# A gated cross-attention block: first h on ScalarE, x of batch 0 placed in PSUM early, an expert product split around the turned h

**Profiler page.** How to read it: one execution, slowest core, us unless ns; L and a number is a source line. 1 busy time by engine, 2 the same in 40 slices (tenths; PEclk the granted TensorE clock), 3 DMA queues, 4 the chain that set the end, 5 groups by cost and what they waited for, 6 DMA issues and landing times.

```text
span 153.4 us, 2772 instructions
## 1 busy us (share of the span) xinstructions
PE 145.3 (95%) x952; PEld 130.8 (85%) x952; DVE 93.4 (61%) x225; ACT 63.8 (42%) x120; POOL 56.3 (37%) x67
## 2 busy tenths in 40 slices
PE   7799899999999999999999999999999999999960
PEld 7574599999888899998888899998888999988960
DVE  1657877747587798537777897365875613141524
ACT  3368599977421118663103057462011165520000
POOL 1127899999819614400144018000163100000101
PEclk9999999999999999999999999999999999999998
DMA  4999998875100055760000344000000110000102
GB/s 143 261 352 363 339 395 268 230 134 150 46 2 0 9 208 163 262 188 1 0 2 0 120 157 136 0 0 0 0 0 0 73 68 0 0 2 4 68 0 68
DMA packets 14416, 16.16 MB, mean 105 GB/s; under 512 B 1732, under 2 KB 9412, under 8 KB 14404
## 3 DMA queue, kind: packets, MB, share of 16 engines
q1 hardware_dynamic: 13876, 15.49, 31.3%
q0 software_dynamic: 528, 0.52, 2.2%
HBM read 12.34 MB, written 3.15 MB: 101 GB/s over the span
## 4 chain that ended last, share of the span: by engine, by line
PE 90%; DMA 3%; DVE 3%; SPq 1%; issue 1%; DVEq 0%
PE down_bank L453 12%; PE down_bank L451 12%; PE down_bank L452 12%; PE up_bank L453 8%; PE up_bank L452 7%; PE up_bank L451 7%; PE down_bank L492 5%; PE lat_bank L451 4%; PE lat_bank L452 4%; PE lat_bank L453 4%; DMA ctx<-in_ctx_dram 3%; PE tok_bank L458 2%; PE ctx_bank L458 1%; PE ctx_bank L453 1%; PE ctx_bank L452 1%; PE ctx_bank L451 1%
## 5 line engine op out<-in xcount | busy, mean ns | idle before, releaser
L451 PE MATMUL down_bank<-down_hi,act_hi 128*128 128x512 f32 (+1 forms) x72 | 27.9, 388 | 0.0
L451 PE MATMUL up_bank<-hT_hi,up_hi 128*128 128x256 f32 x96 | 27.3, 284 | 0.0
L453 PE MATMUL up_bank<-hT_hi,up_lo 128*128 128x256 f32 x96 | 27.2, 283 | 0.0
L452 PE MATMUL up_bank<-hT_lo,up_hi 128*128 128x256 f32 x96 | 27.2, 283 | 0.0
L453 PE MATMUL down_bank<-down_hi,act_lo 128*128 128x512 f32 (+1 forms) x72 | 26.5, 369 | 0.0
L452 PE MATMUL down_bank<-down_lo,act_hi 128*128 128x512 f32 (+1 forms) x72 | 26.4, 367 | 0.0
L1219 POOL TENSOR_TENSOR rstd_x<-rstd_x,neg_half 128x1 f32<-128x1 f32 x16 | 9.3, 602 | 39.2 <-DVE rstd_x L937 33.2
L1219 POOL TENSOR_TENSOR rstd_y<-rstd_y,neg_half 128x1 f32<-128x1 f32 x8 | 4.4, 548 | 45.7 <-DVE rstd_y L937 39.3
L451 PEld LDWEIGHTS up_bank<-hT_hi,up_hi 128*128 128x128 f32 x96 | 18.4, 191 | 0.2
L452 PEld LDWEIGHTS up_bank<-hT_lo,up_hi 128*128 128x128 f32 x96 | 18.4, 191 | 0.1
L453 PEld LDWEIGHTS up_bank<-hT_hi,up_lo 128*128 128x128 f32 x96 | 18.4, 191 | 0.0
(11 more groups left out here) (163 smaller groups left out, 337.7 us busy)
## 6 DMA issues: line engine op xcount, KB each, us to landing
xs<-in_x_dram SPq DMA_DIRECT2D x8, 256.0 KB, 4.1
ctx<-in_ctx_dram SPq DMA_DIRECT2D x8, 256.0 KB, 3.9
raw<-in_L_ffn_up_w_dram SPq DMA_DIRECT2D x4, 512.0 KB, 8.0
raw<-in_L_ffn_down_w_dram SPq DMA_DIRECT2D x4, 512.0 KB, 5.5
out_dram<-xs SPq DMA_DIRECT2D x7, 256.0 KB, 2.1
raw<-in_L_ffn_fc_w_dram SPq DMA_DIRECT2D x2, 512.0 KB, 7.6
raw<-in_ctx_dram SPq DMA_DIRECT2D x16, 64.0 KB, 3.1
q_scratch<-normed SPq DMA_DIRECT2D x4, 256.0 KB, 2.0
```

Source lines behind the costliest of these rows:

```text
L451: pe.matmul(to, a_hi, b_hi, start=begins, stop=False)
L452: pe.matmul(to, a_hi, b_lo, start=False, stop=False)
L453: mm = pe.matmul(to, a_lo, b_hi, start=False, stop=ends)
```

**Starting point.**

| what | value |
|---|---|
| median of 3 runs | 155.08 us (154.78 to 155.92) |
| profiled execution, its own time | 155.22 us |
| its span in the trace | 153.4 us |
| TensorE busy | 145.3 us, 95% |
| VectorE busy | 93.4 us, 61% |
| ScalarE busy | 63.8 us, 42% |
| GpSimd busy | 56.3 us, 37% |
| TensorE share of the chain that ended last | 90% |

**Computes.**

```python
# x, ctx: (8, 128, 512); up_w (512, 1024); down_w (1024, 512)
# fc1_w (512, 256); expert_w (256, 256); fc2_w (256, 512); gate_w (512, 8)
q = LN(x)
sim = softmax(ctx @ q.T * 128**-0.5, over the ctx rows)
x = x + tanh(g_xattn) * (sim contracted with ctx)
h = LN(x)
shared = relu(h @ up_w)**2 @ down_w
route = sum of the top 2 of h @ gate_w
routed = (h @ fc1_w @ expert_w) * route @ fc2_w
x = x + tanh(g_ffn) * (LN(shared + routed) * ln_gamma + ln_beta)
```

**Modification.**

- `place_x(0)`, which starts the accumulation of x of batch 0, moves from behind `attend(0, 0)` to ahead of the first turn; the bank of the first turned ctx becomes `down_bank[1]`. The warm-up matmuls go from 7 to 5.
- h of batch 0 is made by ScalarE as `rstd * x + shift`, with `shift = -mean * rstd` made by VectorE between the statistics and their aggregation for batch 1. VectorE made it before as `(x - mean) * rstd`.
- The product expert times fc2 of the second half of rows is split by k: k = 0 stays ahead of the first up product, k = 1 goes behind its first part.
- ScalarE's split of `up2` goes behind the turned h, its split of `up3` ahead of the second `out_w_hi`; VectorE's second `out_w_lo` goes behind `make_q(1, 0)`.

```diff
-WARM_UP = 7
+WARM_UP = 5
...
         def turned_ctx_bank(n, b):
 
-            return up_bank[0] if is_first(n) and b else ctx_bank
+            return (down_bank[1], up_bank[0])[b] if is_first(n) else ctx_bank
...
-                mm = pe.matmul(attended_bank(0, b)[:], ident[:], xs[:, b, :], start=b == 1, stop=b == 0)
-                if b == 0:
-                    mm.then_inc(attended, 1)
+                pe.matmul(attended_bank(0, b)[:], ident[:], xs[:, b, :], start=True, stop=False)
...
-                    mm = pe.matmul(attended_bank(n, b)[:], probs[:, b, :], ctx[:, b, :], start=b == 0, stop=b == 1)
-                    if b:
-                        mm.then_inc(attended, 1)
+                    pe.matmul(attended_bank(n, b)[:], probs[:, b, :], ctx[:, b, :], start=False, stop=True
+                              ).then_inc(attended, 1)
...
-            def expert_fc2(c):
+            def expert_fc2(c, k):
...
-                product(out_w_bank[c][:],
-                        [(expertT_hi[:, k, c * P:(c + 1) * P], expertT_lo[:, k, c * P:(c + 1) * P],
-                          fc2_hi[:, k, :], fc2_lo[:, k, :]) for k in range(KL)], True, True
-                        ).then_inc(out_w_made, 1)
+                mm = product(out_w_bank[c][:],
+                             [(expertT_hi[:, k, c * P:(c + 1) * P], expertT_lo[:, k, c * P:(c + 1) * P],
+                               fc2_hi[:, k, :], fc2_lo[:, k, :])], k == 0, k == KL - 1)
+                if k == KL - 1:
+                    mm.then_inc(out_w_made, 1)
...
                 up(g, 0)
                 if is_first(g):
+                    expert_fc2(1, 1)
                     transpose_ctx(n, 0)
...
             pe.wait_ge(ident_ready, 1)
+            place_x(0)
             transpose_ctx(0, 0)
...
             attend(0, 0)
-            place_x(0)
             place_x(1)
             attend(0, 1)
-            expert_fc2(0)
+            expert_fc2(0, 0)
+            expert_fc2(0, 1)
             transpose_h(0, 0)
             for a in range(2):
                 transpose_h_half(a)
-            expert_fc2(1)
+            expert_fc2(1, 0)
             both(0)
...
+            def first_h():
+
+                act.wait_ge(shift_ready, 1)
+                act.wait_ge(qT_made, nth(0, 0))
+                act.activation(normed[:, 0, :], attended_bank(0, 0)[:], ACT.Identity, bias=shift[:], scale=rstd["x1"][:, 0, :]
+                               ).then_inc(h_ready, 1)
...
             split_hi("up1")
-            split_hi("up2")
+            first_h()
             hT_hi_part(0, 0)
             for a in range(2):
                 hT_hi_half(a)
+            split_hi("up2")
             keep_x1(0)
             keep_x1(1)
             out_w_hi_part(0)
+            split_hi("up3")
             out_w_hi_part(1)
-            split_hi("up3")
             split_hi("fc1")
...
+            def first_shift():
+
+                dve.wait_ge(rstd_ready["x1"], nth(0, 0))
+                dve.tensor_scalar(shift[:], moments["x1"][:, 0, 0:1], rstd["x1"][:, 0, :], -1.0, ALU.mult, ALU.mult
+                                  ).then_inc(shift_ready, 1)
...
             def make_h_half(a):
                 dve.wait_ge(rstd_ready["x1"], nth(0, 1))
                 dve.wait_ge(qT_made, nth(0, 1))
+                dve.wait_ge(h_ready, nth(0, 0))
...
                 if is_first(g):
                     make_q(n, 0)
+                    out_w_lo_part(1)
                     ctxT_part(n, 0)
...
             x1_stats(0, 0)
-            x1_stats(0, 1)
-            make_h(0, 0)
+            x1_stats(0, 1, first_shift)
             for a in range(2):
                 make_h_half(a)
             hT_lo_part(0, 0)
             for a in range(2):
                 hT_lo_half(a)
             out_w_lo_part(0)
-            out_w_lo_part(1)
             both(0)
```

More of the change, by code:

```diff
@@ L144, in flamingo_block @@
         rstd = {k: sb(f"rstd_{k}", [P, PAIR, 1]) for k in LNS}
+        shift = sb("shift", [P, 1])
         stats_halves = sb("stats_halves", [P, 2, 6])
@@ L214, in flamingo_block @@
         hT_lo_ready = sem("hT_lo_ready")
+        shift_ready = sem("shift_ready")
         h_half_ready = sem("h_half_ready")
@@ L926, in rest, with layernorm_moments @@
                 dve.tensor_tensor(to, whole, f32(hi), ALU.subtract).then_inc(ready, 1)
-            def layernorm_moments(k, src, g, b):
+            def layernorm_moments(k, src, g, b, between=None):
                 dve.bn_stats(stats[k][:, b, :], src).then_inc(stats_ready[k], 1)
+                if between:
+                    between()
                 wait_apart(dve, stats_ready[k], nth(g, b))
@@ L933, in layernorm_moments, with layernorm_stats @@
                 dve.wait_ge(moments_ready[k], nth(g, b))
-            def layernorm_stats(k, src, g, b):
-                layernorm_moments(k, src, g, b)
+            def first_shift():
+                dve.wait_ge(rstd_ready["x1"], nth(0, 0))
+                dve.tensor_scalar(shift[:], moments["x1"][:, 0, 0:1], rstd["x1"][:, 0, :], -1.0, ALU.mult, ALU.mult
+                                  ).then_inc(shift_ready, 1)
+            def layernorm_stats(k, src, g, b, between=None):
+                layernorm_moments(k, src, g, b, between)
                 dve.tensor_scalar(rstd[k][:, b, :], moments[k][:, b, 1:2], EPS, None, ALU.add
@@ L1017, in add_attended, with x1_stats @@
                 dve.tensor_tensor(at, at, attended_bank(n, b)[:], ALU.add).then_inc(x1_ready, 1)
-            def x1_stats(n, b):
+            def x1_stats(n, b, between=None):
                 if is_first(n):
@@ L1023, in x1_stats @@
                     wait_apart(dve, x1_ready, nth(n, b))
-                layernorm_stats("x1", x1_whole(n, b), n, b)
+                layernorm_stats("x1", x1_whole(n, b), n, b, between)
             def make_h(n, b):
```

**After the run.** New time over old: 1.005, so close to no change.

| | before | after |
|---|---|---|
| median of 22 runs each | 155.13 us (154.54 to 156.04) | 156.03 us (155.03 to 156.55) |
| profiled execution, its own time | 155.22 us | 155.79 us |
| its span | 153.4 us | 154.0 us |
| TensorE busy, 6 to 11 us | 3.76 of 5.00 us | 4.35 of 5.00 us |
| TensorE busy, 16 to 20 us | 3.29 of 4.00 us | 3.79 of 4.00 us |

The ratio is 1.005 with a 95% interval of 1.0032 to 1.0068: the kernel became slower by half a per cent, some 0.8 us. The median lies 0.3 us above the upper end of the forecast range.

The account below looks back on a forecast made before the run. A zigzag between engines bounds the kernel before the first group's up product, TensorE from there on. About 0.25 us gained, 0.2 to 0.4 perhaps given back: 154.95 us expected, practically no change, range 154.3 to 155.7.

Parts of the forecast that it names:

- The lag: Behind the turned h, ScalarE's first relu comes about 1.0 us later, and with it the third act_lo, 32.02 to 33.05.
- The give-back: At the first latent product, which gets its bank near 33.9 instead of 33.5: some 0.2 to 0.4 us may be lost again.
- it should cost nothing there: Ahead of the first turns: the 0.86 us product placing x of batch 0 fits where TensorE later idles 0.96 us.
- The h of batch 0 by ScalarE: Made at about 15.4 to 16.0, so its turn begins near 16.1, not 16.88, and the up product near 18.7.
- The net gain of the front: Up to the up product: 0.95 us earlier minus 0.69 us of fc2 matmuls only moved behind its first part, about 0.25 us.
- Attend of batch 1: In the front: its probs are not ready before about 13.1, so it ends some 0.65 us earlier and not 0.86.

**Why the prediction was wrong: two costs, one sized too small and one not seen.**

The kernel became slower by half a per cent (155.13 to 156.03 us, ratio 1.005), some 0.8 us, and two causes of about the same size account for it: 0.48 us are lost where TensorE waits for work that ScalarE does too late, and the rest, 0.3 to 0.5 us, ahead of the first scores product, where a product that was taken to be free delays it.

**The larger loss in the trace: ScalarE's lag stalls TensorE at the first latent product.** The latent product is that of h with fc1, in the feed-forward part of the first group. In the trace, 0.48 us more lie between the first and the fourth scores product, that is between the front and the scores of batch 3 (27.27 us against 26.79). The third `act_lo` of this group (VectorE's remainder part of the activations, made behind ScalarE's relu and square) frees the bank that the latent product writes; it started at 33.23 us where it had started at 32.02, and TensorE idled 0.42 us for it. With a single 0.52 us copy moved behind the third square on ScalarE and nothing else, the 0.48 us were gone (26.75 us between the two products) and the ratio was 1.0023 in place of 1.005 (intervals 1.0002 to 1.0045 and 1.0032 to 1.0068). With nothing of the change, but 1.2 us of useless work on ScalarE, the kernel before lost 0.60 us in the same stretch and took 1.003 of its time. The prediction had this mechanism, and its size was off in two terms:
- The lag was forecast as 1.0 us and was 1.23. ScalarE's run from behind the turned h to the first relu took 6.79 us (18.16 to 24.95) where it had taken 5.12 (18.60 to 23.72). Of the 1.67 us more, 0.95 are the split of `up2` and the rest is mainly the 0.61 us in which ScalarE idled for the second part of the expert product, now behind the first up product; 0.44 us of earlier start come off. With the product expert times fc2 left undivided, the third `act_lo` started at 32.16 us.
- The give-back was forecast as 0.2 to 0.4 us and was 0.65: TensorE reached the scores of batch 2 0.17 us ahead of before (in the timelines they start at 32.60 us, 24.17 behind the line that ends the first scores at 8.43, against 32.71, 24.34 behind 8.37), and the scores of batch 3 0.48 us behind. Only 0.42 of that is idle time. The 12 latent products and the restart took 1.70 us from 34.07 to 35.77, and 1.46 us from 33.77 to 35.23 without a stall. The matmuls were no slower: counted from its own start, the first of them to the end of the last took 1.71 us before (33.52 to 35.23) and 1.70 after. But in an unbroken stream a matmul starts before the one ahead of it has ended, and a stall loses this overlap too, here about 0.24 us on top of the idle time.

**The step that failed: "it should cost nothing there".** The prediction took the identity product that places x of batch 0 for 0.86 us of work that TensorE's idle gap of 0.96 us would take up. It doesn't stand in that gap but ahead of the first turns (the transposes of ctx and q that the first scores need), and there TensorE was still at half speed: the product took 2.04 us. It put TensorE and two copies of ScalarE on the path to the first scores, where the landing of ctx of batch 1 (6.85 us) had been the limit. A useless product of this kind in the kernel before, with 5 warm-up products in place of 7 and all else as it was, cost 0.29% (interval 0.04% to 0.55%), all of it ahead of the first scores. With the product put behind the first two turns, where TensorE had idled, 7 warm-up products, and ScalarE's copy moved too, the kernel took 1.0004 of before. The step from 1.0023 to 1.0004 is smaller than the intervals of the two runs (1.0002 to 1.0045, 0.9979 to 1.0029), so that pair alone does not size it. Taken over all runs, the four kernels with an early product lose 0.3 to 0.6 us ahead of the first scores and the three other changed ones -0.1 to 0.1 us: this second cost is there, and its size, 0.3 to 0.5 us, is rough. What of it comes from the warm-up products, 5 in place of 7 in all four, no run tells apart; but the early product alone held TensorE until 5.6 to 5.7 us (5.37 in one run), where the first turn of the kernel before began at 4.30.

**The sum.** The forecast was not what its own terms give either. 155.08 us before, less 0.25 gained, plus 0.2 to 0.4 given back, makes 155.03 to 155.23, not 154.95. With what was measured, 0.17 gained, 0.65 given back and 0.3 to 0.5 for the early product, the kernel loses 0.8 to 1.0 us, as it did within the noise.

**What was right.** The h of batch 0 by ScalarE let the turn start near 16.1 us (16.15), and the up product near 18.7 (18.60). The net gain of the front was forecast as 0.25 us and was 0.17. Attend of batch 1 started only when its probabilities were there (13.20), as said, but ended 0.39 us earlier and not 0.65 (14.34 us against 14.73): started behind idle time it took 1.14 us in the chain, where it had taken 0.87 in an unbroken stream.

**Why even the cured kernel isn't faster.** With the copy on ScalarE moved and the early product placed behind the first two turns, the stretch between the first and the fourth scores product took 26.79 us, just as before. The front's 0.17 us were lost again at the same place. ScalarE's lag was only made smaller, and the latent product still started when the third `act_lo` let it: 0.15 us behind its end (33.09 and 33.24 us), and so with 0.10 us of overlap and not 0.25. A second wait lies closely behind. With the product expert times fc2 left undivided, and the early product kept, the front gained 0.43 us up to the scores of batch 2, as TensorE no longer waited for the `lo` part of the turned h; but then the latent product waited for `fc_lo`, the `lo` part of fc1: nine subtractions on GpSimd until 25.69 us, and then a transfer that landed at 33.11. That stretch took 26.76 us, no less than before. So the division of the product brought nothing here: it cost TensorE some 0.26 us and ScalarE 0.61.

What stays open is the price of each part by itself in the mean over many executions, as the executions of the kernel before alone range over 1.5 us (154.54 to 156.04) and only one of each kernel was traced. The other parts, VectorE's moved `lo` part and ScalarE's reordered splits, had no run of their own; they are all in the kernel that took 1.0004 of before.

**What to carry to other kernels.**

Where an engine runs without a gap for ten microseconds, an item moved ahead of its queue is a delay of everything behind it: follow it to the next buffer that the busiest engine needs, and count the lost overlap (here 0.24 us) with the stall. A wait for work that was itself postponed (the divided product) adds its idle time to the same queue. Moving a piece of work behind a product helps only if that product's operands are ready by then; here they were not, and the moved piece would have filled the wait. And an idle gap of TensorE can only take work that stands there in program order; the same product ahead of the first turns ran at half speed and took 2.04 us in place of 0.86.

**What the runs showed of the hardware.**

- TensorE's first microseconds are slow without the granted clock showing it. The granted clock stood at 1.00 in every microsecond from 1 to 8 us, yet the early identity product of 128x512 in float32 took 1.80 to 2.04 us in the chain where 0.86 is usual (2.04 against 1.02 us when each is counted from its own start), and the four matmuls of the first turn took from 0.60 to 1.08 us of busy time. The durations, not the clock column, show the lower one of the two levels (1.2 and 2.4 GHz) here. In every kernel the warm-up products began at 1.06 us without interruption up to 3.56 us or later, and still the moment of the change differed: in the kernel before, the turn of q at 5.27 us was at full speed (0.66 us for four products), in the kernel with x back behind attend, which has the same 7 warm-up products, the turn at 5.37 us was not (1.03 us). The Trainium skill says under "TensorE: Matmul & The Clock Gate", in the section "What's actually happening" of Part 1, that the moment of the change isn't tied to the start of the kernel and so varies. The traces agree as far as they go: there is one of each kernel, and these two kernels had the same matmuls up to there.
- h by ScalarE took 0.78 us for 128x512 with two operands of one value per partition (scale and shift), a plain copy of this shape 0.60 us, and VectorE had taken 0.81 us for the same h. The Trainium skill says under "ScalarE: Activation LUTs", in the section "What ACT_TABLE_LOAD costs", that each such operand adds about 93 ns; by that, 0.60 and two of them give an estimate of 0.79 us, and the trace agrees.
- A stall costs TensorE more than its idle time. Twelve latent matmuls added 1.70 us to the chain after a stall and 1.46 us in an unbroken stream, though from the start of the first to the end of the last they took 1.70 and 1.71 us: in the stream the first began 0.25 us ahead of the end of the work before it.
